# Attention and FFN on one TensorE: taking the half slots two at a time

## The edit

In the main stage TensorE goes through the half slots in pairs: first the score units of both, then the dependent steps of both, then the FFN matmuls of both. No instruction, wait or buffer is added or taken away, and the programs of the other engines stay as they are.

```diff
-            for hs in range(32):
-                if i < 16 and hs == 0:
+            for h2 in range(0, 32, 2):
+                if i < 16 and h2 == 0:
                     t.wait_ge(s["ld%d" % (i % 2)], 64 * (8 * b + i // 2 + 1))
-                if hs in UNIT_AT:
+                for hs in (h2, h2 + 1):
+                    if hs not in UNIT_AT:
+                        continue
                     h, sl, kind, c, part = UNIT_AT[hs]
                     if kind == "T":
                         if c < 2 and i < 16:
...
                             self.pe_window(t, n, c, sl)
                         else:
                             self.pe_piece(t, n, c, part, sl)
-                if i < 16 and hs in HS_PCS:
-                    self.pe_pcs(t, n, HS_PCS.index(hs))
-                if i > 0 and hs + 32 in HS_PCS:
-                    self.pe_pcs(t, n - 1, HS_PCS.index(hs + 32))
-                if i > 0:
-                    self.pe_second(t, b, n - 1, hs)
-                self.pe_ffn(t, b, i, hs)
+                for hs in (h2, h2 + 1):
+                    if i < 16 and hs in HS_PCS:
+                        self.pe_pcs(t, n, HS_PCS.index(hs))
+                    if i > 0 and hs + 32 in HS_PCS:
+                        self.pe_pcs(t, n - 1, HS_PCS.index(hs + 32))
+                    if i > 0:
+                        self.pe_second(t, b, n - 1, hs)
+                for hs in (h2, h2 + 1):
+                    self.pe_ffn(t, b, i, hs)
```

## What the kernel has to compute

```python
xn = layernorm(x)                        # x: (16, 2048, 1024)
# attention, 16 heads of 64, segments of 64 rows
q, k, v = heads(xn @ Wq.T), heads(xn @ Wk.T), heads(xn @ Wv.T)
scores = where(causal, q @ k.T / 8, -inf)
out_t = softmax(where(same or previous segment, scores, -inf)) @ v
att = softmax(scores)
pcs = (att.reshape(b, H, 32, 64, L) * exp(index_decays)[..., None]).sum(-2)  # sum over a segment's rows
w = exclusive_scan(carry * mega + pcs); w = w / (w.sum(-1) + eps)
kv = einsum('bhrs,bshd,bshe->brhde', w, k, v)
y = tw * out_t + (1 - tw) * (q @ kv)
s = y @ Wc.T
# FFN: 1024 -> 3072 -> 1024, integer weights / 127
f = (silu(xn @ Wg.T) * (xn @ Wu.T)) @ Wd.T
out = x + s * silu(f)
```

## Where the time went without the edit

| | before |
|---|---|
| median of 3 runs | 2711.93 us |
| the profiled execution: its time / span | 2714.77 / 2713.2 us |
| TensorE matmul busy (share of the span) | 2348.6 us (87%) |
| VectorE busy | 1635.1 us (60%) |
| ScalarE busy | 1337.8 us (49%) |
| GpSimd busy | 409.3 us (15%) |
| granted TensorE clock, cores | 0.955 to 0.960 |
| L853 exponential, 128x1024, ScalarE, mean | 997 ns |
| chain that ended last | PE 52%, DVE 18%, issue 11%, DMA 11%, ACT 6% |

### Its profile

One profiled execution on the slowest core, in us unless ns is written; L12 is line 12 of the kernel. 1 busy time (PEld: TensorE's weight loads), 2 busy tenths in 40 slices (PEclk: granted clock), 3 DMA queues, 4 the chain that ended last, 5 costly groups with the idle time before them and its releaser, 6 DMA issues.

```text
span 2713.2 us, 53678 instructions; the slowest of 8 cores (2692.0 to 2713.2 us)
## 1 busy us (share of the span) xinstructions
PE 2348.6 (87%) x17760; PEld 1006.7 (37%) x17760; DVE 1635.1 (60%) x2919; ACT 1337.8 (49%) x3235; POOL 409.3 (15%) x407
## 2 busy tenths in 40 slices
PE   0898699799999999997659978999999999999867
PEld 0443233333344333333224433344333333443323
DVE  1533588478767767883334217766786787677612
ACT  1324566466656655662103236655665666566400
POOL 1000111211111111111230001112111111111105
PEclk9999799899999999998879988999999999999978
DMA  8666997644335434325596454344434433453238
GB/s 168 198 209 154 215 221 170 166 136 121 108 116 161 128 119 147 115 66 148 190 313 206 152 155 125 117 128 150 133 106 131 135 116 106 128 156 108 73 112 294
DMA packets 167980, 407.05 MB, mean 150 GB/s; under 512 B 50976, under 2 KB 73760, under 8 KB 166048
## 3 DMA queue, kind: packets, MB, share of 16 engines
q1 hardware_dynamic: 149232, 357.45, 43.2%
q0 software_dynamic: 18480, 46.15, 9.2%
HBM read 323.85 MB, written 109.05 MB: 160 GB/s over the span
## 4 chain that ended last, share of the span: by engine, by line
PE 52%; DVE 18%; issue 11%; DMA 11%; ACT 6%; POOLq 1%; POOL 1%; DVEq 1%; SPq 0%; ACTq 0%
PE ps_xy L1607 12%; PE ps_xy L1628 12%; DVE nm L1132 6%; PE ps_s L1353 5%; DVE pool L1227 5%; DMA pool<-x 3%; PE ps_xy L1353 3%; PE ps_s L1368 3%; DMA pool<-scr_wd 2%; ACT pool L842 2%; PE ps_pm L1493 2%; PE ps_s L1463 2%; DMA out<-pool 2%; PE ps_s L1450 2%; PE ps_pm L1543 2%
## 5 line engine op out<-in xcount | busy, mean ns | idle before, releaser
L1607 PE MATMUL ps_xy<-pool 128*128 128x512 bf16 x3072 | 795.3, 383 | 34.4 <-DVE pool L1242 21.8
L853 ACT ACTIVATE pool<-ps_s,nm 128x1024 bf16<-128x1024 f32 (+4 forms) x480 | 478.6, 997 | 417.9 <-DVE nm L1132 414.5
L1132 DVE TENSOR_REDUCE nm<-ps_s 128x1 f32<-128x1024 f32 (+4 forms) x480 | 510.7, 1064 | 166.4 <-PE ps_s L1468 148.1
L1628 PE MATMUL ps_xy<-pool 128*128 128x512 bf16 x1536 | 381.4, 388 | 57.4 <-DMA pool<-scr_wd 29.1
L1227 DVE TENSOR_TENSOR pool<-pool 128x1024 bf16<-128x1024 bf16 (+8 forms) x768 | 364.7, 518 | 28.4 <-PE ps_pm L1546 23.9
L1607 PEld LDWEIGHTS ps_xy<-pool 128*128 128x128 bf16 x3072 | 247.4, 98 | 351.8 <-issue 149.4
L424 POOL TENSOR_TENSOR pool<-pool,rt 128x768 bf16<-128x768 bf16 x128 | 191.1, 1507 | 1010.5 <-DVE rt L1183 1010.2
L842 ACT ACTIVATE pool<-ps_s,nm 128x192 bf16<-128x192 f32 x512 | 208.7, 419 | 196.8 <-DVE nm L1122 193.9
L1242 DVE SCALAR_TENSOR_TENSOR pool<-pool,ps_xy 128x512 f32<-128x512 f32 x192 | 132.1, 688 | 167.9 <-ACT pool L911 159.9
L1463 PE MATMUL ps_s<-pool 64*128 64x512 bf16 (+3 forms) x928 | 190.5, 374 | 40.7 <-ACT pool L842 33.6
L1628 PEld LDWEIGHTS ps_xy<-pool 128*128 128x128 bf16 x1536 | 135.5, 99 | 236.4 <-issue 108.0
(11 more groups left out here) (126 smaller groups left out, 2801.1 us busy)
## 6 DMA issues: line engine op xcount, KB each, us to landing
pool<-scr_gu SPq DMA_DIRECT2D x168, 512.0 KB, 3.8
pool<-scr_wd SPq DMA_DIRECT2D x56, 768.0 KB, 8.8
pool<-x SPq DMA_DIRECT2D x64, 512.0 KB, 7.7
pool<-qD SPq DMA_DIRECT2D x64, 256.0 KB, 6.0
pool<-kD SPq DMA_DIRECT2D x64, 256.0 KB, 6.9
pool<-qtD SPq DMA_DIRECT2D x64, 256.0 KB, 8.2
out<-pool SPq DMA_DIRECT2D x32, 512.0 KB, 6.8
pool<-wguT POOLq DMA_DIRECT2D x24, 512.0 KB, 9.2
```

The source lines that it names most:

```text
L853: a.activation(out=self.E[:, e0:e0 + w], in_=self.ring[sl][:, 0:w], func=AF.Exp, bias=self.nm[hp][:, j:j + 1], accum_out=self.acc[hp][:, j ...
L1132: ch.did(v.tensor_reduce(out=self.nm[n % 2][:, j:j + 1], in_=self.ring[sl][:, 0:w], axis=AXX, op=ALU.max, negate=True), s["mx"], NPC * n + ...
L1607: mm = t.matmul(ps, self.wgu[U % NWG][:, 1024 * part + 128 * dc:1024 * part + 128 * dc + 128], self.xb[:, 512 * dc:512 * dc + 512], start= ...
L1628: mm = t.matmul(ps, self.h[:, 512 * hc + 128 * tc:512 * hc + 128 * tc + 128], self.wd[:, 512 * hc:512 * hc + 512], start=hc == 0, stop=hc ...
```

## Timing with the edit

Change in run time: +2.5%.

With the half slots taken in pairs the kernel takes 2778.76 us, and the ratio to the kernel before is 1.0248 (95% interval 1.0228 to 1.0268): it is slower by some 67 us. One of its four runs (2833.7 us) was slow, with one die at a lower granted clock, and all ratios here compare undisturbed runs on both sides. The span of the slowest core in the profiled execution is 2775.4 us, against 2713.2 us before. From the first to the last FFN matmul the main stages lie between 295 and 1298 us and between 1640 and 2614 us before, and between 295 and 1330 us and between 1677 and 2679 us after; the second one starts later than the 1480 us given further up.

A forecast was written before the change was run, and what follows sets the result against it. TensorE was taken to set the time in the main stages (busy 426.30 of 450 us); near 100 us from switches and about 20 from the SiLU wait, half to two thirds taken back, left about 60: 2652 us, range 2590 to 2722.

The forecast's parts named there:

- Saving at the switches: TensorE's entries into FFN, scores and dependent steps: 0.2 us saved for each of about 512 pairs, near 100 us.
- The FFN's wait for the SiLU product: TensorE's gate/up matmuls: their wait, 8.7 us in 750, should go as the FFN starts later, about 20 us in all.
- The slack: Odd score unit's ring slot: reuse time falls from three half slots (some 5.5 us) to one pair (3.7 us).
- half to two thirds of the 120 us: Part of TensorE's saving expected to turn into waits, leaving about 60 us, 2.2%.
- 3 us or more: Path through the odd score unit's slot: VectorE maximum 1.06 us, ScalarE exponential 1.0 us, and what is queued before them.
- 4.4 us of VectorE's work per pair: Where VectorE also multiplies values by weights, it has some 4.4 us per pair, so TensorE's saving turns into waits.
- The strongest way to the other side: Odd unit waits 0.35 us per pair beyond 0.23 gained: about 60 us slower, 2772 us; chance of slower 0.16.

## Afterwards

### Why the prediction was wrong

The prediction was 2652 us, 60 us faster; measured were 2778.8 us, 67 us slower.

- **The main cause.** Two of the 32 half slots of a head, 25 and 29, hold transposes that write into a PSUM slot whose last unit went out two half slots earlier and must first be read by its exponential. In pairs these transposes stand ahead of the four or six FFN matmuls and the dependent steps of the half slot before them, which had filled this time. They waited 61.2 us for the exponential, where before they waited for none. With these two units moved early and nothing else, the kernel was 1.73% slower (47 us, interval 0.90% to 2.57%); with the whole change and these two put back, the loss fell from 2.48% to 0.86%. Of these 44 us only 20 us were waiting; 23 us were matmuls at the lower clock.
- **Saving at the switches: right in kind, too large.** The prediction said that a group of matmuls pays 0.11 us behind another kind of work, and counted 0.2 us for each of 512 pairs, about 100 us. Eight gate/up matmuls took 1.83 us instead of twice 0.97 us. With the two units put back, TensorE's busy time fell by 61.7 us, which is 0.12 us in each pair, and the FFN matmuls alone by 67.7 us. It is not the kind of work that costs but the tiling: in the kernel before, a matmul of a score unit (tiling 64*128) starts 0.31 us after a gate/up matmul (128*128), where the next gate/up matmul starts 0.22 us after it (medians), while behind a 128x192 window matmul in the tiling 128*128 a gate/up matmul starts after 0.08 us, as soon as another window matmul would. The Trainium skill, "TensorEngine Tiling (Array Packing)", Key Properties, says that a change of tiling mode drains the engine; the trace agrees, with the 0.31 against 0.22 us.
- **The FFN's wait for the SiLU product: right.** It was priced at about 20 us and went from 21.8 us to nothing.
- **The slack: the step that failed.** The prediction took back "half to two thirds of the 120 us" for lost slack (which leaves 40 to 60 us; it went on with 60). Without the SiLU wait, the waits of the main stages for ScalarE and VectorE rose from 110 to 242 us, so more than the whole saving was taken back. The prediction looked at score units that follow an even unit of the pair before, and set a path of "3 us or more" against a pair of 3.7 us. The waits of the score pieces, which it had in view, rose only from 66 to 78 us. It did not look at the transposes, which follow an odd unit of the pair before, here unit 23. Theirs is the longer path: 5.44 us from the unit to the release. ScalarE was still in the four exponentials of a window unit, the tanh came behind them, VectorE's SiLU product waited for the tanh (1.45 us idle), and the maximum stood behind that product. The trace of the kernel before already had this path: there the exponential ended 5.3 us after unit 23 began, and the transposes came 0.15 us later, so no work ahead of them could be taken away without a wait. Nor did it look at the window units and the scan; it named the kv products, whose wait rose from 10.1 to 36.9 us, but its 4.4 us of VectorE's work per pair stands in no row.
- **The clock: not in the prediction.** In the kernel after, behind 1.65 us of idle time eight FFN matmuls took 3.14 us and not 1.90. 28 FFN groups of the main stages ran slow in its trace, 15 before, and their excess grew from 13 to 37 us; the time at the lower clock level in the main stages grew from 78 to 117 us. With four spare matmuls laid into that wait in half of the heads the loss fell from 2.48% to 1.63%, though the transposes came no earlier. The Trainium skill, "TensorE: Matmul & The Clock Gate", A second HAM failure mode: psum-queue depth-cycling, describes a kernel in which frequent short idle times between matmul groups make the clock swing between its two levels; this trace agrees in kind, with 0.98 against 1.00 granted between 700 and 1150 us.
- **The strongest way to the other side was in part the one that happened.** It gave 2772 us for a wait of 0.35 us in each pair. The size is near, by luck, as the shape is not: it was no even spread over 512 pairs but 49 waits at two units, 24 of them over 1.5 us, with the clock behind them, and a spread of shorter ones at the kv products (36.9 us), the window units (29.6 us), the scan (25.8 us) and the score pieces.

What is left when the two units are back, 0.86%, adds up: 90 us more waits against 61.7 us less busy time. Which of those waits is worth most was not tried one by one. The other two orders that keep the FFN halves together, at the end of the pair or in its middle, were slower than before too (by 0.78% and 1.41%), each with other waits. So no order tried here keeps the saving, and whether one exists is open.

### What to carry to other kernels

When engines hand work to each other in fixed orders, the independent matmuls between two dependent steps are not only work: they are the time in which the other engines answer. Before grouping like work, list for every step what it waits for, how long that path is from the trace (with what stands ahead of it in the other engines' queues), and how much of TensorE's work lies between; one step with too little loses more than many switches save. A step that does not wait in the trace may still have no slack: look at how long before it the result it needs was there. Price an idle stretch of TensorE with the matmuls behind it, since they may run at the lower clock.

### What the runs showed of the hardware that was not expected

- An idle stretch of 1.65 us in an otherwise busy TensorE was in most cases followed by an FFN group at the lower clock, for 1.1 to 1.7 us more: on the eight cores of the kernel after, behind 120 of 189 waits of the transposes over 1.5 us. With 1.3 to 1.4 us in the same places, after VectorE's order was changed, the group behind them ran at full speed all 174 times.
- Four thrown-away matmuls per head, in half of the heads, were worth 23 us (from two runs). Of the 37 us between the whole change and the variant with VectorE's maximum first (1.36% of 2718 us; the variant's interval is wide, 0.15% to 2.09% of loss), the shorter wait explains only 8 us, and 26 us are FFN groups that no longer ran slow.
- A switch between 64*128 tiles and the full array cost TensorE 0.1 us each; a switch between two kinds of work in the same tiling cost nothing (0.08 us from a window matmul to a gate/up matmul, as between two window matmuls).
